# The opening of a fused attention stage: order of the first loads, of the weight folds and of the first normalisation

## What was changed

The loads are parted into two lists with a semaphore each. The first half image of tokens is loaded first, then `g` and the weights of keys and values, then all else; the load of `br`, a broadcast, is moved to the end of its list. ScalarE folds and rounds the keys' and values' weights after the first list, and the queries' weights after the second, still before its first unit of the loop. VectorE splits the former after the first normalisation (just before `T0_0`), and the latter just before `K0_0`. TensorE's transposes wait for no weights; its first `K` waits for the first split, its first `Q` for the second.

```diff
-            loads = [(wq, ...), (wk, ...), (wv, ...), (wo[:, :, :], ...),
-                     (wr[:, :, :], ...), (br[:, :], io["br"].partition_broadcast(P)), (g[:, :], io["g"]),
-                     (headof[:, :, :], io["headof"]), (headsel, io["headsel"]), (dup[:, 0], io["c_dup0"]), (dup[:, 1], io["c_dup1"])]
+            first = [(g[:, :], io["g"]), (wk, ...), (wv, ...)]
+            loads = [(wq, ...), (headsel, io["headsel"]), (wo[:, :, :], ...),
+                     (wr[:, :, :], ...), (headof[:, :, :], io["headof"]),
+                     (dup[:, 0], io["c_dup0"]), (dup[:, 1], io["c_dup1"]), (br[:, :], io["br"].partition_broadcast(P))]
...
                 def before():
+                    load_t(0, 0, 0)
+                    for dst, src in first:
+                        sp.dma_start(dst, src).then_inc(wkv_in, 16)
                     for dst, src in loads:
                         sp.dma_start(dst, src).then_inc(w_in, 16)
-                    for t in range(2):
-                        for h in range(2):
-                            load_t(t, t, h)
+                    for t, h in ((0, 1), (1, 0), (1, 1)):
+                        load_t(t, t, h)
...
-                pe.wait_ge(w_in, 16 * len(loads))
-                pe.wait_ge(s_split, 1)
...
+                            if t == 0 and x == "K0_0":
+                                pe.wait_ge(s_split, 1)
+                            if t == 0 and x == "Q0_0":
+                                pe.wait_ge(w_in, 16 * len(loads))
+                                pe.wait_ge(s_split, 2)
...
-                act.wait_ge(w_in, 16 * len(loads))
+                act.wait_ge(wkv_in, 16 * len(first))
                 nc.scalar.mul(ag[:, 0], g[:, :], float(HD) ** -0.5).then_inc(s_act, 1)
                 act.wait_ge(s_act, 1)
-                nc.scalar.copy(headselr[:, :], headsel).then_inc(s_act, 1)
+                for k in range(KC):
+                    nc.scalar.activation(wk[:, k, :], wk[:, k, :], ACT.Copy, scale=ag[:, 0, k:k + 1]).then_inc(s_act, 1)
+                    nc.scalar.activation(wv[:, k, :], wv[:, k, :], ACT.Copy, scale=g[:, k:k + 1]).then_inc(s_act, 1)
+                act.wait_ge(s_act, 2 * KC + 1)
+                nc.scalar.copy(wh[:, :, C:], q[:, 1, :, 0:2 * KV]).then_inc(s_act, 1)
+                act.wait_ge(w_in, 16 * len(loads))
                 for k in range(KC):
                     nc.scalar.activation(wq[:, k, :], wq[:, k, :], ACT.Copy, scale=ag[:, 0, k:k + 1]).then_inc(s_act, 1)
-                    nc.scalar.activation(wk[:, k, :], wk[:, k, :], ACT.Copy, scale=ag[:, 0, k:k + 1]).then_inc(s_act, 1)
-                    nc.scalar.activation(wv[:, k, :], wv[:, k, :], ACT.Copy, scale=g[:, k:k + 1]).then_inc(s_act, 1)
-                act.wait_ge(s_act, 3 * KC + 2)
+                nc.scalar.copy(headselr[:, :], headsel).then_inc(s_act, 1)
+                act.wait_ge(s_act, 3 * KC + 3)
                 nc.scalar.copy(wh[:, :, 0:C], wq).then_inc(s_act, 1)
-                nc.scalar.copy(wh[:, :, C:], q[:, 1, :, 0:2 * KV]).then_inc(s_act, 1)
...
-                v.wait_ge(s_act, 3 * KC + 4)
-                nc.vector.tensor_tensor(wl[:, :, 0:C], wq, wh[:, :, 0:C].bitcast(F32), ALU.subtract)
-                nc.vector.tensor_tensor(wl[:, :, C:], q[:, 1, :, 0:2 * KV], wh[:, :, C:].bitcast(F32), ALU.subtract).then_inc(s_split, 1)
-                v.wait_ge(s_split, 1)
...
                 for t, x in periods(DVE_ORDER):
                     p = t % 2
+                    if t == 0 and x == "T0_0":
+                        v.wait_ge(s_act, 2 * KC + 2)
+                        nc.vector.tensor_tensor(wl[:, :, C:], q[:, 1, :, 0:2 * KV], wh[:, :, C:].bitcast(F32), ALU.subtract).then_inc(s_split, 1)
+                    if t == 0 and x == "K0_0":
+                        v.wait_ge(s_act, 3 * KC + 4)
+                        nc.vector.tensor_tensor(wl[:, :, 0:C], wq, wh[:, :, 0:C].bitcast(F32), ALU.subtract).then_inc(s_split, 1)
+                        v.wait_ge(s_split, 2)
```

More of the change, by code:

```diff
@@ L1060, in attention @@
         spare = [sem(f"spareq{i}") for i in range(3)]
-        w_in, s_act, s_pool, s_split = sem("wq_in"), sem("fold_act"), sem("fold_pool"), sem("fold_dve")
+        w_in, wkv_in, s_act, s_pool, s_split = sem("wq_in"), sem("wkv_in"), sem("fold_act"), sem("fold_pool"), sem("fold_dve")
         tb_in = [[sem(f"tb_in{i}{h}") for h in range(2)] for i in range(2)]
@@ L1135, in attention @@
         with nc.Block() as block:
-            loads = [(wq, io["wq_t"].rearrange("(k p) d -> p k d", p=P)), (wk, io["wk_t"].rearrange("(k p) d -> p k d", p=P)),
-                     (wv, io["wv_t"].rearrange("(k p) d -> p k d", p=P)), (wo[:, :, :], io["wo_t"].rearrange("(k p) d -> p k d", p=P)),
-                     (wr[:, :, :], io["wr"].rearrange("(k p) d -> p k d", p=P)), (br[:, :], io["br"].partition_broadcast(P)), (g[:, :], io["g"]),
-                     (headof[:, :, :], io["headof"]), (headsel, io["headsel"]), (dup[:, 0], io["c_dup0"]), (dup[:, 1], io["c_dup1"])]
+            first = [(g[:, :], io["g"]), (wk, io["wk_t"].rearrange("(k p) d -> p k d", p=P)), (wv, io["wv_t"].rearrange("(k p) d -> p k d", p=P))]
+            loads = [(wq, io["wq_t"].rearrange("(k p) d -> p k d", p=P)), (headsel, io["headsel"]), (wo[:, :, :], io["wo_t"].rearrange("(k p) d -> p k d", p=P)),
+                     (wr[:, :, :], io["wr"].rearrange("(k p) d -> p k d", p=P)), (headof[:, :, :], io["headof"]),
+                     (dup[:, 0], io["c_dup0"]), (dup[:, 1], io["c_dup1"]), (br[:, :], io["br"].partition_broadcast(P))]
             @block.sync
```

## The computation

```python
t = _to_tokens(x)
t = t + attn(_ln_t(t), g, wq, wk, wv, wo)     # 8 x 1024 tokens, 512 channels
...
h = _rmsnorm(x, g)                            # g: one factor per channel
q = (h @ wq.T).reshape(B, S, 8, 64) * scale   # wq: 512 x 512
k = (h @ wk.T).reshape(B, S, 4, 64) * scale   # wk, wv: 256 x 512
v = (h @ wv.T).reshape(B, S, 4, 64)
Q = _phi(q)                                   # max(elu(x), -0.99) + 1
K = _phi(k)
KV = jnp.sum(K * v, axis=2)
K_sum = jnp.sum(K, axis=2)
Z = jnp.einsum('bhsd,bhd->bhs', Q, K_sum)[..., None]
Y = Q * KV[:, :, None, :] / (Z + 1e-06)
return Y @ wo.T
```

## The kernel as it stood

| what | before |
|---|---|
| timed runs, median | 4540.18 us (4539.75 to 4542.08) |
| the profiled execution | 4538.06 us, span 4536.2 us |
| TensorE matmul busy | 4007.8 us (88%) |
| VectorE busy | 2786.4 us (61%) |
| ScalarE busy | 1687.8 us (37%) |
| GpSimd busy | 820.9 us (18%) |
| mean granted TensorE clock | 0.943 of full speed |

### Its profile

One profiled execution on the slowest core, in us unless ns is written; L12 is line 12 of the kernel. 1 busy time (PEld: TensorE's weight loads), 2 busy tenths in 40 slices (PEclk: granted clock), 3 DMA queues, 4 the chain that ended last, 5 costly groups with the idle time before them and its releaser, 6 DMA issues. The chain is left out here.

```text
span 4536.2 us, 55301 instructions
## 1 busy us (share of the span) xinstructions
PE 4007.8 (88%) x19160; PEld 2827.2 (62%) x19160; DVE 2786.4 (61%) x5240; ACT 1687.8 (37%) x2714; POOL 820.9 (18%) x985
## 2 busy tenths in 40 slices
PE   2699999999999999999958999999812999999998
PEld 1466666666666666666635666666512777777776
DVE  5576666777666777766635666666674554555553
ACT  1354444454444444444422222222101444444442
POOL 3121222121221212122110000000011122222221
PEclk9799999999999999999979999999855999999999
DMA  8222222322222222232120111111202454555543
GB/s 317 101 101 84 101 99 87 106 92 97 95 94 99 94 102 96 87 103 92 66 90 13 64 59 58 57 57 48 78 32 62 151 152 136 159 156 155 145 137 84
DMA packets 162511, 454.56 MB, mean 100 GB/s; under 512 B 21784, under 2 KB 24168, under 8 KB 161856
## 3 DMA queue, kind: packets, MB, share of 16 engines
q1 hardware_dynamic: 143824, 402.47, 25.4%
q0 software_dynamic: 18416, 48.55, 5.0%
HBM read 372.00 MB, written 79.44 MB: 100 GB/s over the span
## 5 line engine op out<-in xcount | busy, mean ns | idle before, releaser
L590 PE MATMUL ring<-xnh,wt 128*128 128x512 f32 x1152 | 486.9, 423 | 9.3 <-ACT xnh L737 6.5
L592 PE MATMUL ring<-xnh,wt 128*128 128x512 f32 x1152 | 461.4, 401 | 0.0
L591 PE MATMUL ring<-xnl,wt 128*128 128x512 f32 x1152 | 461.3, 400 | 0.0
L700 PE MATMUL ring<-wcf,yb 128*128 128x512 f32 x1024 | 457.7, 600 | 0.0
L929 DVE SCALAR_TENSOR_TENSOR cv<-raw,cw,cv 128x512 f32<-128x512 f32 x432 | 355.3, 822 | 97.2 <-ACT cv L773 81.7
L969 DVE TENSOR_TENSOR es<-es,gm 128x512 f32<-128x512 f32 x256 | 206.5, 812 | 310.4 <-ACT es L797 310.3
L1847 ACT CAST wdh<-wdr 128x1024 fp32r<-128x1024 f32 x176 | 184.2, 1048 | 470.8 <-PE psD L1832 289.2
L700 PEld LDWEIGHTS ring<-wcf,yb 128*128 128x128 f32 x1024 | 190.7, 191 | 215.8 <-issue 215.8
L1917 DVE TENSOR_TENSOR wdl<-wdr,wdh 128x1024 fp32r<-128x1024 f32 x176 | 215.2, 1224 | 178.0 <-ACT wdh L1847 178.0
L1945 DVE TENSOR_TENSOR al<-av,ah 128x512 fp32r<-128x512 f32 (+1 forms) x176 | 121.8, 692 | 326.5 <-ACT ah L1864 326.5
L590 PEld LDWEIGHTS ring<-xnh,wt 128*128 128x128 f32 x1152 | 223.3, 194 | 113.1 <-issue 50.4
(11 more groups left out here) (309 smaller groups left out, 8107.0 us busy)
## 6 DMA issues: line engine op xcount, KB each, us to landing
wt<-win_split SPq DMA_DIRECT2D x288, 512.0 KB, 3.2
wdr<-in_w_down SPq DMA_DIRECT2D x176, 512.0 KB, 3.8
wur<-in_w_up SPq DMA_DIRECT2D x32, 682.5 KB, 5.3
rows<-xrow SPq DMA_DIRECT2D x64, 272.0 KB, 2.1
gx<-in_x_ch SPq DMA_DIRECT2D x8, 2048.0 KB, 14.0
xc<-in_x_ch SPq DMA_DIRECT2D x16, 1024.0 KB, 5.0
xres<-in_x_tok SPq DMA_DIRECT2D x64, 256.0 KB, 3.7
tokens<-xres SPq DMA_DIRECT2D x64, 256.0 KB, 2.0
```

What stands on the lines that cost most here:

```text
L590: nc.tensor.matmul(out[:, :], wt[:, s, 0, q], xnh[:, i, :], start=(i == 0), stop=False)
L591: nc.tensor.matmul(out[:, :], wt[:, s, 0, q], xnl[:, i, :], start=False, stop=False)
L592: mm = nc.tensor.matmul(out[:, :], wt[:, s, 1, q], xnh[:, i, :], start=False, stop=(i == KC - 1))
L700: mm = nc.tensor.matmul(out[:, :], yb[:, d, :], wcf[:, d, :], start=(d == 0), stop=(d == NZ - 1))
```

## Forecast, written ahead of the run

Attention's opening was taken as one serial chain of waits; the first projection at about 2347, 15 us earlier, less 0.5 us of that gain for a later clock rise, gave likeliest 4525.7 us, range 4521 to 4530.5.

## Measured

The kernel needs nearly the same time, 0.32% less.

The changed kernel takes 4524.48 us (median of 8 runs, 4518.95 to 4528.37) where the kernel before, run beside it, takes 4539.45 us (median of 8). The ratio is 0.9968 with a 95% interval of 0.9957 to 0.9979: about 15 us faster, 10 to 20 by the interval. Forecast were 4525.7 us, between 4521 and 4530.5. The profiled execution took 4528.37 us.

A forecast was written before the change was run, and what follows sets the result against it.

The forecast's parts named there:

- The opening is serial, and its shift passes through to the end: Attention's opening: one chain of waits with TensorE idle; everything later hangs on the first projection, so 15 us earlier passes through.
- The last load of the weights lands later: Attention's loads: one megabyte of tokens now goes ahead of the last load, putting its landing at about 2338.3.
- bound of 3.4 us: Attention's loads: a megabyte of tokens ahead of the last load, at 306 GB/s, delays it 3.4 us at most.
- ScalarE's work for the queries behind that load: ScalarE after the last load: four folds (0.70 us each), one small copy and the rounding (1.90), about 5.2 us together.
- from the first copy of transposed rows to the first projection: End of the opening: at most the 3.97 us of before, rather 3.4, as the transposes are done by then.
- strongest counter-case: Opening: broadcast lands near 2349 after all token and row loads; start about 2358, time 4545 us; no separate chance given.
- The step that was off: Projections' start: transposes end some 9 us ahead, so the clock may rise later after the start; 0.5 us taken off.

## Afterwards

### Why the prediction was right, and where one step was off

The main cause: TensorE's first projection comes 15.9 us sooner after attention's first load (23.95 us instead of 39.83), because normalising, transposing, the splits of the weights and the folds of the keys' and values' weights no longer stand in one row behind the last load. From that load's landing to the first projection it was 26.55 us before (2335.62 to 2362.17) and is 8.11 now (2346.30 to 2354.41), while the load itself lands 2.56 us later. The kernel ends 15.0 us sooner (4539.45 to 4524.48 us). When eight more copies on ScalarE stretched the opening of the changed kernel to 39.26 us, it took 4539.65 us, as before. In all the kernels the time goes with the opening (the stretch from attention's first load to TensorE's first projection, in one profiled execution of each):

| kernel | opening | less than before | time | less than before |
|---|---|---|---|---|
| before | 39.83 | | 4540.02 | |
| only the order of VectorE and TensorE changed | 28.26 | 11.57 | 4530.4 | 9.6 |
| changed, but all of ScalarE's folds behind the last load | 29.52 | 10.31 | 4529.7 | 10.3 |
| changed, but the first tokens loaded after the weights | 27.16 | 12.67 | 4526.7 | 13.3 |
| changed, with eight more copies | 39.26 | 0.57 | 4539.65 | 0.4 |
| changed | 23.95 | 15.88 | 4524.48 | 15.0 |

(The changed kernel was timed beside other runs of before, with 4539.45 us; its gain is taken from those. By the intervals each gain in the last column is known to about 5 us either way.) The profiles show it directly: what comes behind the first projection took 2174.0, 2173.9, 2174.6, 2169.6, 2170.6 and 2172.2 us to the end of the span, in the order of the table. That differs by 5 us at most and doesn't follow the opening.

Point by point:

- The opening is serial, and its shift passes through to the end: right, as the table shows.
- The last load of the weights lands later, because a megabyte of tokens goes ahead of it: forecast for 16.0 us after the first load, measured 15.84, against 13.28 before. Of its bound of 3.4 us for that delay the prediction took 2.7 without saying why; measured were 2.56. The Trainium skill says in DMA: Bandwidth & Descriptors, section Queues, rings and completion order, that each DMA engine takes up the descriptors of a ring in their order, though they need not complete in it. The runs fit the first half: what is issued ahead delays what is behind it, and with the tokens put back behind the weights the last load landed at 13.12 us. But they don't show the descriptors' order itself, and the delay is already there when the last load is issued: 10.08 us after the first load, 7.31 with the tokens put back. From its issue to its landing it is 5.8 us in both.
- ScalarE's work for the queries behind that load (four folds, a small copy, the rounding): forecast 5.2 us, measured 4.90 (2346.30 to 2351.20); from the first copy of transposed rows to the first projection 3.4 forecast, 3.21 measured. Together the first projection was forecast for some 24.7 us after the first load, and came at 23.95. The wait for the load is nearly a tie: ScalarE had worked on the keys' and values' weights until 0.99 us before, so that an earlier landing could give no more than that.
- The prediction's strongest counter-case was that the broadcast, now the last load, lands only when all the tokens behind it have come. It landed by 2346.30, 5.8 us after its issue at 2340.54, while the loads behind it were still running.
- The step that was off is the clock's. The prediction took off 0.5 us in case the clock rises later after the projections' start, as the transposes now end long before them (7.9 us ahead, 9 forecast). It rose 5.3 us after the first projection (2354.41 to 2359.70), and before that change 6.0 us after it (2362.17 to 2368.2), so the term measured no cost. Nor do the other profiles tie the rise to the pause ahead of the projections. It came 6.0 us after the first projection where TensorE had stood idle for 1.50 us (before), and 3.6 us after it where it had for 23.23 (eight more copies); in all six profiles the rise that ended the slow projections came after 3.6 to 6.0 us. The Trainium skill, in TensorE: Matmul & The Clock Gate, Part 1, calls the throttled state the resting one, which activity lifts; in the trace of the changed kernel, too, the granted clock is at its lower level (1.2 GHz) as the projections begin after idle time (0.50 for 5.3 us), and at the upper (2.4 GHz) after some microseconds of them (0.98).

That the forecast of 4525.7 us lies within 1.2 us of the measured time is in part luck, since the timed runs give the gain only as 10 to 20 us. The sharper test is the opening's length, 24.7 us forecast and 23.95 measured.

The prediction didn't say which part of the change is worth how much, and the parts don't add up. With the engines' order changed, the opening takes 28.26 us with the old loads and folds, 27.16 with the early fold but the tokens behind the weights, 29.52 with the tokens first but the folds late, and 23.95 with both. Tokens first without the early fold makes the opening longer than the order alone (29.52 against 28.26): the transposes then begin as soon as 12.7 us after the first load (2327.84 to 2340.53), but ScalarE starts folding only at 16.0 us (2343.88), as the last load has been put off, where with the old loads it started at 13.2 (2328.23 to 2341.44). The early fold alone leaves ScalarE waiting 5.13 us for transposed rows. Each shortens the branch that the other leaves as the longer one.

### What to carry to other kernels

Where a stage opens with all engines idle, write down the branches that meet at the first useful matmul, here rows (load, normalise, transpose) and weights (load, fold, round, split), and take each operation out of the row in which it waits for another branch's data. Reordering the engines gave most of it with the loads as they were (11.6 of 15.9 us); loading the tokens first paid only together with the early folds (alone it made the opening 1.3 us longer). With a gain of 0.3% and runs that scatter by some 3 to 6 us to either side, read the length of the stretch itself in the trace, and use the timed runs to see that it passes through.

### What was not expected

At one and the same pause of TensorE the clock fell in some profiles and not in others. Ahead of the second divisor (`z1`) of the first image TensorE stands idle for 3.4 us; in the profile of the kernel before the clock fell around that pause, while in the profile of the changed kernel it didn't, although the engines' work there is the same. The eight matmuls behind the pause took 6.37 us before:

```profile
2427.53 6.37 PE L1246 MATMUL qR<-q,kb 128*8 128x512 f32 x8 [3.43 <-issue]
```

In the changed kernel they took 3.59:

```profile
2419.52 3.59 PE L1250 MATMUL qR<-q,kb 128*8 128x512 f32 x8 [3.42 <-issue]
```

Windows of the kernel before, counted 57.5 and 67.5 us after its first projection, show granted clocks of 0.83 and 0.73:

```profile
2419.67:2429.67 10.00, 6.57 (x19) 2.73 (x18) 6.53 (x7) 1.23 (x2) 0.00 (x0) 0.83 0.00 0
2429.67:2437.00 7.33, 6.28 (x14) 1.93 (x12) 3.07 (x6) 0.00 (x0) 0.00 (x0) 0.73 0.00 0
```

As long after its first projection, the changed kernel ran at 1.00 (being ahead, it is already at its first output matmuls in the second window):

```profile
2411.91:2421.91 10.00, 6.58 (x21) 2.83 (x20) 6.29 (x7) 1.23 (x2) 0.00 (x0) 1.00 0.00 0
2421.91:2429.00 7.09, 5.92 (x17) 2.73 (x16) 5.84 (x6) 0.00 (x0) 0.00 (x0) 1.00 0.00 0
```

From the first projection to the first output matmul it is 74.9 us before (2362.17 to 2437.1) and 71.9 after (2354.41 to 2426.3). The experiments took 72.8 (only the engines' order), 74.8 (folds late), 70.6 (tokens late) and 70.3 us (more copies), which doesn't follow the length of the opening. Behind the same pause of 3.42 us the eight matmuls took 6.50 and 6.32 us in the first two of these, and 3.59 in the other two. What decides it stays open, as does whether it is the same in every execution of a kernel. In one profile these 3 us would pass for a part of the change; the kernel with eight more copies takes the time of before although its profile is as quick there as that of the changed kernel.

The clock also rose and fell once more within the opening: between the first transpose and the first projection of the changed kernel it averaged 0.65, in a stretch whose only TensorE work is 3.58 us of transposes at its start, and was at 0.50 again when the projections began. It was at 1.00 from 2346.5 to 2349.0, when the transposes had already ended. And the unchanged layer ahead of attention differed from one profiled execution to another by up to 8.4 us: attention's first load was issued between 2322.34 and 2330.69 us of the span in these six profiles.
